# Three of seven first-layer blocks computed as three products of rounded parts and rests

**Profile.** One profiled execution on the slowest core, in us unless ns is written; L12 is line 12 of the kernel. 1 busy time (PEld: TensorE's weight loads), 2 busy tenths in 40 slices (PEclk: granted clock), 3 DMA queues, 4 the chain that ended last, 5 costly groups with the idle time before them and its releaser, 6 DMA issues.

```text
span 684.9 us, 11694 instructions
## 1 busy us (share of the span) xinstructions
PE 664.5 (97%) x3222; PEld 489.4 (71%) x3222; DVE 548.8 (80%) x1522; ACT 455.7 (67%) x1447; POOL 487.8 (71%) x427
## 2 busy tenths in 40 slices
PE   2889999999999999999999999999999999999998
PEld 1467777777887777777787777777787777777783
DVE  5578899989669898989669898989749898989910
ACT  3266867687466867777556876777557776768812
POOL 6779898878567788868657788878748564656710
PEclk9999999999999999999999999999999999999999
DMA  7362120203012030303103030302103020210000
GB/s 245 106 211 59 44 71 27 85 6 104 7 40 71 21 90 10 101 6 94 18 22 88 3 106 7 98 14 75 37 2 106 5 91 16 75 32 1 1 1 0
DMA packets 35399, 37.64 MB, mean 55 GB/s; under 512 B 17885, under 2 KB 21085, under 8 KB 35206
## 3 DMA queue, kind: packets, MB, share of 16 engines
q1 hardware_dynamic: 30214, 35.58, 16.3%
q0 software_dynamic: 5120, 1.32, 2.1%
HBM read 9.75 MB, written 0.00 MB: 14 GB/s over the span
## 4 chain that ended last, share of the span: by engine, by line
PE 94%; POOL 3%; DMA 1%; issue 1%; ACT 0%; DVE 0%; ACTq 0%; POOLq 0%
PE ps L832 66%; PE ps L798 13%; PE ps L813 5%; PE ps L807 5%; POOL emb_first L377 3%; PE ps L906 1%; DMA emb_first<-in_tables,rows_first 1%; PE ps L940 1%; PE ps L767 1%; PE ps L774 1%; PE ps L757 0%; PE ps L945 0%; DMA ids_first<-in_ids_first 0%; PE ps L782 0%; PE ps L911 0%
## 5 line engine op out<-in xcount | busy, mean ns | idle before, releaser
L412 POOL TENSOR_TENSOR acc<-acc,tmp_z 128x512 f32<-128x512 f32 x256 | 331.4, 1295 | 133.6 <-ACT tmp_z L530 124.1
L706 DVE SCALAR_TENSOR_TENSOR acc<-ps,x0t,acc 128x128 f32<-128x128 f32 x1152 | 322.8, 343 | 66.8 <-PE ps L832 64.7
L530 ACT ACTIVATE tmp_z<-ps,x0t 128x128 f32<-128x128 f32 x1024 | 293.5, 371 | 120.7 <-PE ps L832 119.6
L832 PE MATMUL ps<-k1h,x1h 128*128 128x512 f32 x640 | 306.4, 479 | 1.7 <-DVE x1l L661 1.7
L832 PE MATMUL ps<-k1l,x1h 128*128 128x512 f32 x640 | 253.6, 396 | 0.0
L832 PE MATMUL ps<-k1h,x1l 128*128 128x512 f32 x640 | 252.7, 395 | 0.0
L832 PEld LDWEIGHTS ps<-k1h,x1h 128*128 128x128 f32 x640 | 120.5, 188 | 54.5 <-DVE acc L706 22.4
L832 PEld LDWEIGHTS ps<-k1l,x1h 128*128 128x128 f32 x640 | 120.9, 189 | 40.9 <-issue 16.6
L832 PEld LDWEIGHTS ps<-k1h,x1l 128*128 128x128 f32 x640 | 120.7, 189 | 29.4
L383 POOL DMA_INDIRECT emb<-in_tables,rows_now x120 | 115.1, 959 | 20.1 <-POOL acc L412 8.3
L798 PE MATMUL ps<-p,k0w 120*128 120x512 f32 x224 | 114.5, 592 | 0.0
(11 more groups left out here) (62 smaller groups left out, 189.1 us busy)
## 6 DMA issues: line engine op xcount, KB each, us to landing
v<-u SPq DMA_DIRECT2D x315, 80.0 KB
k1raw<-in_k SPq DMA_DIRECT2D x5, 512.0 KB, 9.4
k2w<-in_k SPq DMA_DIRECT2D x1, 2560.0 KB
diag<-x0t SPq DMA_DIRECT2D x128, 10.0 KB
emb<-in_tables,rows_now POOLq DMA_INDIRECT x120
w<-in_W_top SPq DMA_DIRECT2D x1, 768.0 KB
emb_first<-in_tables,rows_first POOLq DMA_INDIRECT x40, 2.5
consts<-in_consts SPq DMA_DIRECT2D x1, 564.0 KB, 4.1
```

Of the source, the lines that this page charges most:

```text
L412: nc.gpsimd.tensor_tensor(acc[:, n % 2, ACC:, :], acc[:, n % 2, ACC:, :], tmp_z[:, (adds(k) - 1) % TMP_RING, :, :], ALU.add).then_inc(s_ad ...
L530: last_ = nc.scalar.activation(out[:, r, :], ps[:, k % BLK_BANKS, r * H:(r + 1) * H], ACT.Copy, scale=x0t[:, q % 2, n, m:m + 1])
L706: nc.vector.scalar_tensor_tensor(out=out, in0=src, scalar=factor, in1=out, op0=ALU.mult, op1=ALU.add).then_inc(s_y4, 1)
L832: mm = nc.tensor.matmul(ps[:, k % BLK_BANKS, :], x_[:, q % 2, cols], w_[:, R * b:R * (b + 1), :].rearrange("p m o -> p (m o)"), start=(i = ...
```

**Timings so far.**

| what | value |
|---|---|
| time, median of 3 runs | 687.11 us |
| profiled execution, its own time / span of its profile | 686.99 us / 684.9 us |
| TensorE (PE) busy | 664.5 us, 97% |
| VectorE (DVE) busy | 548.8 us, 80% |
| GpSimd (POOL) busy | 487.8 us, 71% |
| ScalarE (ACT) busy | 455.7 us, 67% |
| granted TensorE clock | 0.998 |
| chain that ended last | PE 94%, POOL 3%, DMA 1%, issue 1% |
| first layer, L798, 224 records (two to a product) | 114.5 us, 592 ns each |

**Reference program.**

```python
# x0: 512 x 40 x 16, from 40 tables; layer 1 is the first pass of the loop (x = x0)
for k in (k0, k1, k2):                      # 128 outputs each
    x = jnp.einsum('bhd,bmd,ohm->bod', x, x0, k)
    outputs.append(jnp.sum(x, axis=-1))
...
h = relu([outputs, dense_ctx] @ W_top1 + b_top1); h = relu(h @ W_top2 + b_top2); y = h @ W_top3
```

**Modification.** Blocks 1, 3 and 5 of each chunk's first layer, from the second chunk on, are computed as three F32R products: ScalarE copies the block rounded to F32R (`ph`), the rest (`pl`) is made by GpSimd (blocks 1 and 5) or VectorE (block 3), and TensorE multiplies `k0h` by `ph`, `k0l` by `ph` and `k0h` by `pl`. The weights' parts are made once at the start. The slots of the blocks move: products of VectorE from 5, 9, 13, ... to 5, 8, 12, ..., those of TensorE from 9, 13, 17, 21, 25, 29, 33 to 9, 14, 17, 22, 25, 30, 33. For space, `tmp_z` and `y` now lie in buffers that are free by then.

```diff
-AT_PAIRS = [5 + 4 * i for i in range(K1B)]
+AT_PAIRS = [5, 8, 12, 16, 20, 24, 28]
-MM_LAG = 4
+AT_MM = [9, 14, 17, 22, 25, 30, 33]
+AT_MM_0 = [12, 17, 20, 24, 27, 31, 34]      # the first chunk's slots
+SPLIT_BLOCKS = (1, 3, 5)
+SPLIT_BY = {1: "POOL", 3: "DVE", 5: "POOL"}
+HIGH_AFTER, LOW_AFTER = 1, 3
...
+            def low_p(c, i):                 # GpSimd; VectorE has the same
+                n = split_no(c, i)
+                pool.wait_ge(s_ph, n + 1)
+                nc.gpsimd.tensor_tensor(pl[:, n % 2, :], p1[:, (K1B * (c % CHUNKS) + i) % P1_RING, :],
+                                        ph[:, n % 2, :].bitcast(F32), ALU.subtract).then_inc(s_pl[n % 2], 1)
...
# GpSimd, slot s: after the add of slot s, before a gather of slot s
+                    for i in SPLIT_BLOCKS:
+                        if SPLIT_BY[i] == "POOL" and s == pairs_at(t, q)[i] + LOW_AFTER and not (last and q == CHUNKS - 1):
+                            low_p(t * CHUNKS + q + 1, i)
...
+            def high_p(c, i):                # ScalarE, slot pairs_at + HIGH_AFTER
+                n = split_no(c, i)
+                act.wait_ge(s_p1, c * K1B + (BASE + i + 1))
+                if n >= 2:
+                    old_c, old = divmod(n - 2, len(SPLIT_BLOCKS))
+                    act.wait_ge(s_mm1, BASE + (old_c + 1) * K1B + SPLIT_BLOCKS[old] + 1)
+                nc.scalar.copy(ph[:, n % 2, :], p1[:, (K1B * (c % CHUNKS) + i) % P1_RING, :]).then_inc(s_ph, 1)
...
# TensorE, layer1
-                nc.tensor.matmul(ps[:, ACC1, :], k0w[:, i, :], p1[:, (K1B * q + i) % P1_RING, :],
-                                 start=(i == 0), stop=(i == K1B - 1)).then_inc(s_mm1, 1)
+                if c > 0 and i in SPLIT_BLOCKS:
+                    n = split_no(c, i)
+                    b = SPLIT_BLOCKS.index(i)
+                    pe.wait_ge(s_ph, n + 1)
+                    pe.wait_ge(s_pl[n % 2], n // 2 + 1)
+                    for w_, x_ in ((k0h, ph), (k0l, ph), (k0h, pl)):
+                        mm = nc.tensor.matmul(ps[:, ACC1, :], w_[:, b, :], x_[:, n % 2, :], start=False, stop=False)
+                else:
+                    mm = nc.tensor.matmul(ps[:, ACC1, :], k0w[:, i, :], p1[:, (K1B * q + i) % P1_RING, :],
+                                          start=(i == 0), stop=(i == K1B - 1))
+                mm.then_inc(s_mm1, 1)
...
-                            if s == pairs_at(t, q)[i] + MM_LAG:
+                            if s == mm_at(t, q)[i]:
                                 layer1(c + 1, nq, i)
```

More of the change, by code:

```diff
@@ L188, in build @@
         acc = sb("acc", [P, 2, ACC + R, H])
-        tmp_z = sb("tmp_z", [P, TMP_RING, R, H])
         x2t = sb("x2t", [P, 2, H])
@@ L216, in build @@
         top = k1raw[:, :, :].rearrange("p m o -> p (m o)")
+        tmp_z = top[:, (N1 + N2) // P * B:].rearrange("p (i r h) -> p i r h", i=TMP_RING, r=R)
         h1 = top[:, 0:N1 // P * B].rearrange("p (i b) -> p i b", b=B)
         h2 = top[:, N1 // P * B:(N1 + N2) // P * B].rearrange("p (i b) -> p i b", b=B)
-        y = sb("y", [1, B])
+        y = u1[0:1, :]
+        k0h = sb("k0h", [KP, len(SPLIT_BLOCKS), H], F32R)
+        k0l = sb("k0l", [KP, len(SPLIT_BLOCKS), H], F32R)
+        ph = sb("ph", [KP, 2, CH], F32R)
+        pl = sb("pl", [KP, 2, CH], F32R)
         ps = ctx.enter_context(nc.psum_tensor("ps", [P, 8, CH], F32))
@@ L268, in build @@
         s_p1 = sem("s_p1")
+        s_k0h = sem("s_k0h")
+        s_k0l = sem("s_k0l")
+        s_ph = sem("s_ph")
+        s_pl = [sem(f"s_pl{i}") for i in range(2)]
         s_mm1 = sem("s_mm1")
@@ L284, in misc_count, with split_no, mm_at @@
             return BASE + MISC0 + MISC_ORDER.index((t, q, what, i)) + 1 if t >= 0 else BASE
+        def split_no(c, i):
+            return (c - 1) * len(SPLIT_BLOCKS) + SPLIT_BLOCKS.index(i)
+        def mm_at(t, q):
+            return AT_MM_0 if t == q == 0 else AT_MM
         def spread_count(t, q):
@@ L542, in tile @@
                         nc.scalar.copy(z2[:, slice(t * P, (t + 1) * P)], gsb[:, M, 0:P]).then_inc(s_z2, 1)
+                    for i in SPLIT_BLOCKS:
+                        if s == pairs_at(t, q)[i] + HIGH_AFTER and not (last and q == CHUNKS - 1):
+                            high_p(c + 1, i)
                     if s == AT_X1 and not (last and q == CHUNKS - 1):
@@ L571, in _ @@
             round_k1(4)
+            act.wait_ge(s_k0w, 1)
+            nc.scalar.copy(k0h[:, :, :], k0w[:, 1:6:2, :]).then_inc(s_k0h, 1)
             lead_x1(0, 0)
@@ L657, in pairs, with low_p @@
                 multiply(at, ps[0:KP, U1_BANK, :], v[:, at % V_RING, :])
+            def low_p(c, i):
+                n = split_no(c, i)
+                dve.wait_ge(s_ph, n + 1)
+                nc.vector.tensor_tensor(pl[:, n % 2, :], p1[:, (K1B * (c % CHUNKS) + i) % P1_RING, :],
+                                        ph[:, n % 2, :].bitcast(F32), ALU.subtract).then_inc(s_pl[n % 2], 1)
             def rest_x1(c, slot):
@@ L715, in tile @@
                                 pairs(t + (q + 1) // CHUNKS, (q + 1) % CHUNKS, i, misc_count(t, q, "U1", 0))
+                        for i in SPLIT_BLOCKS:
+                            if SPLIT_BY[i] == "DVE" and s == pairs_at(t, q)[i] + LOW_AFTER:
+                                low_p(c + 1, i)
                         if s == AT_X1 + 1:
@@ L735, in _ @@
             rest_k1(4)
+            dve.wait_ge(s_k0h, 1)
+            nc.vector.tensor_tensor(k0l[:, :, :], k0w[:, 1:6:2, :], k0h[:, :, :].bitcast(F32),
+                                    ALU.subtract).then_inc(s_k0l, 1)
             rest_x1(0, 0)
@@ L892, in _ @@
             pe.wait_ge(s_k1l, 5)
+            pe.wait_ge(s_k0l, 1)
             pe.wait_ge(s_zero, 5)
```

**After the run.** The edit cost 6.4% of the run time.

The changed kernel takes 730.39 us (median of 4 runs, 729.18 to 733.52) against 687.23 us of the kernel before on the same chip: slower by 6.4%, ratio 1.0639, 95% interval 1.0605 to 1.0672. The forecast was 715 us with a range to 727. The profiled execution took 733.52 us, its span is 731.7 us.

A forecast was written before the change was run, and what follows sets the result against it. TensorE was taken to bound the kernel: 15 x 1.1 us (block 1) + 15 x 1.6 (block 5) - 3 x 1.0 (third-layer products) - 7 (saving) = about 30 us more, 717; lowered to 715 us, range 697 to 727.

The forecast's parts named there:

- The mechanism: TensorE bounds the kernel and waits for GpSimd's rests behind its adds of slots 9 and 27; slower: 0.87.
- The saving: On TensorE, three F32R products at 0.70 us replace a 0.85 us float32 block: 0.15 us for 45 blocks, 7 us.
- Block 5: Rest behind GpSimd's add of slot 27, wanted after slot 30: 1.6 us wait, about 1 us filled in three chunks.
- Block 1: Rest behind GpSimd's add of slot 9, ready at 321.2; TensorE ends slot 14 at about 320.05: 1.1 us wait.
- Block 3, whose rest VectorE makes, should fit: Block 3's rest on VectorE was expected to fit; the sum has no wait for it.
- The strongest way to the other side: GpSimd runs far enough ahead for both rests, TensorE keeps its 7 us: 680 us; faster by over 0.2%: 0.10.

**Why the direction was right and the size was not.**

The forecast said: slower by 28 us, since TensorE bounds the kernel, saves 7 us by cheaper products and loses some 37 us by its sum (it took a little less) waiting for two rests that stand too late in GpSimd's program. The kernel came out slower by 43 us.

- *The mechanism.* Shown. The main cause of the slowdown is that TensorE, which had almost no idle time, waits for GpSimd's rests of blocks 1 and 5: 38.9 us of recorded idle time, 43 us by distances between starts. With only those two rests left out the kernel took 683.07 us, and with all rests left out 680.03 us, against 730.39 us with them; the kernel before took 686 us beside both. For the most part it is a matter of order and not of GpSimd's total work: moving the subtractions one slot ahead, so that block 5's comes before the add of slot 27, took the loss at block 5 from 22.1 to 2.3 us and left that at block 1 at 20.0; the kernel took 707.62 us. With later slots on TensorE as well it took 695.61 us, 8 us more than the kernel before, so order is not all of it.
- *The saving: a float32 block at 0.85 us, three F32R products at 0.70, 7 us in all.* Nearly right. The three products cost 0.70 us where nothing waits. In the kernel without rests most chunks are 0.46 us shorter than before, three times 0.15, and that kernel was 5.8 us faster than the one before.
- *Block 5.* The sum put its rest behind GpSimd's add of slot 27 and had TensorE wait 1.6 us in 15 chunks, about 1 us less in the three where third-layer products stand between: 21 us. Right in size: 22.1 measured, 1.8 us in most steady chunks and 0.1 in those three. It is so partly by luck, as two errors cancel. The sum had left out ScalarE's rounding, which stands ahead of the eviction of slot 27: that began 0.82 us after the slot's last product started, where it was 0.43 before. But from the end of that eviction to the end of the rest it took 2.6 us and not 2.9. With 0.15 us from the end of the rest to TensorE's product the wait is 0.2 us longer than said. None of this was tried alone.
- *Block 1.* The sum had its rest behind GpSimd's add of slot 9 and TensorE waiting 1.1 us in each of 15 chunks. This is one of the two steps that failed. The 1.1 us came from one steady chunk and were taken for all. In that chunk they were 1.11, in the steady ones 1.1 to 1.5, and the last two chunks, which have no gathers, have none. But the first three waits are 4.1, 2.5 and 2.3 us: up to there GpSimd issues a gather about every 3.1 slots, later about every 3.7, and in the first chunk TensorE's slot comes two slots after GpSimd's and not three. What each of the two does was not tried alone. 16.5 us said, 21.2 measured. The forecast then took 2 us off its sum because the lag would vary between chunks; it varies, but the long ones outweigh the missing ones.
- *The clock, not in the sum.* The other failed step: the sum priced every wait at its own length. In or just after the recorded waits of 4.0, 2.3 and 2.1 us the granted clock fell to 0.50, 1.2 GHz, for 13.7 us in all, with products every 0.43 us instead of 0.23. That is about 6 us in the profiled execution and, by the granted clocks of the other three runs (0.993 to 0.995 instead of 0.988), some 2 to 3 us in those; both are estimates. The Trainium skill's page "TensorE: Matmul & The Clock Gate", Part 1, has the gate follow how busy TensorE has lately been, with half rate as one of its two states; the 0.50 here agrees. A wait of 2.5 us at 77 us and the steady waits of 0.9 to 1.7 us were followed by no such fall.
- *Block 3, whose rest VectorE makes, should fit.* Right at its place: 0.7 us in all. But it fits by luck of the moment. With TensorE's slots moved later, VectorE's subtraction met GpSimd's adds and grew from 0.92 to 1.7 us.

So in the profiled execution 44 us of waits where the sum had 37.5, 6 us of clock and some 2 us of restarts (0.07 us after each wait: the product that follows comes after 0.30 us instead of 0.23), less 7 saved, make 45 us; it was 46.5 us longer than the one before. With 2 to 3 us of clock the same sum gives some 42 us, beside 43 between the medians. The miss of 15 us is thus no single thing: nearly 5 us at block 1, 2 to 3 of clock, 2 of restarts, 2 taken off without need, about 2 at blocks 3 and 5 and 1 of the saving.

The strongest way to the other side had been that both rests come in time, at 680 us. That is what the kernel without rests took; with all rests kept no version here reached it, the best being 695.61 us.

**What to carry to other kernels.**

When work is handed to an engine that "has room", ask not for its share of busy time (GpSimd had 29% free) but for the latest thing ahead of the new instruction in that engine's program, and add up from that thing's own releaser to the consumer's slot. Do the sum apart for the first chunks, where GpSimd has more gathers to issue, and look for a slower clock behind long waits of TensorE: here it came with three of the four waits of over 2 us. An instruction moved to another moment can meet another neighbour: look at what other engines do with the same memory at the new place.

**What the runs showed of the hardware.**

VectorE's subtraction with both operands in SBUF, 120 x 512 float32, takes 0.68 us alone, 0.91 to 0.94 us in the steady chunks, where it meets 0.4 us of GpSimd's adds, 1.65 to 1.88 us where adds run beside nearly all of it, and up to 2.37 us; a smaller one (128 x 160) went from 0.42 to 3.36 us beside three GpSimd operations in a row. Beside the issue of a gather alone (0.54 us of overlap) it stayed at 0.68 us. The products of VectorE that read one operand from PSUM stay at 0.67 to 0.70 us in every kernel. The Trainium skill's page "SBUF — State Buffer", section "Who interferes with whom", says: "A DVE instruction with two SBUF inputs contends with a GpSimd instruction that reads SBUF". The rows here agree, and add that it is not always the later one alone that pays: VectorE's subtraction that began 0.43 us ahead of an add took 2.30 us all the same, and the two adds beside it took 3.01 us instead of 2.73. The smaller one, where it began up to 0.1 us ahead of an add, stayed at 0.43 to 0.45 us, and the add took 1.46 us instead of 1.30.
